# Last attention chunk in two stretches of 256 queries, and the quantizer on VectorE in each batch's fourth chunk

**Profiler page.** One profiled execution on the slowest core, in us unless ns is written; L12 is line 12 of the kernel. 1 busy time (PEld: TensorE's weight loads), 2 busy tenths in 40 slices (PEclk: granted clock), 3 DMA queues, 4 the chain that ended last, 5 costly groups with the idle time before them and its releaser, 6 DMA issues.

```text
span 987.4 us, 23423 instructions; the slowest of 8 cores (982.3 to 987.4 us)
## 1 busy us (share of the span) xinstructions
PE 926.2 (94%) x8713; PEld 422.0 (43%) x8713; DVE 528.6 (54%) x1283; ACT 684.5 (69%) x710; POOL 224.0 (23%) x295
## 2 busy tenths in 40 slices
PE   2999999999999999999999999999999999999985
PEld 0444444444444433333444444444444444445542
DVE  0111188537874256543148738852787427776744
ACT  0136666777777799899744566777777779899840
POOL 5014322221212111212122322222212112121200
PEclk9999999999999999999999999999999999998988
DMA  9999542510143042311242341242423201133111
GB/s 117 144 169 204 73 64 35 147 56 18 43 94 97 10 57 46 84 54 40 48 68 42 90 125 34 60 112 54 66 50 86 92 15 18 31 105 106 39 60 33
DMA packets 99694, 71.25 MB, mean 72 GB/s; under 512 B 70656, under 2 KB 89088, under 8 KB 99584
## 3 DMA queue, kind: packets, MB, share of 16 engines
q1 hardware_dynamic: 78768, 50.88, 21.3%
q0 software_dynamic: 20816, 18.88, 14.6%
HBM read 55.05 MB, written 16.78 MB: 73 GB/s over the span
## 4 chain that ended last, share of the span: by engine, by line
PE 78%; DMA 6%; ACT 5%; DVE 5%; issue 3%; POOL 2%; DVEq 1%; SPq 0%; POOLq 0%; ACTq 0%
PE ps L326 47%; PE ps L659 16%; PE ps L543 15%; DMA WV<-wvt 4%; ACT PT L572 4%; DMA QT<-QB 1%; DVE OS L706 1%; DVEq L790 1%; DVE SM L791 1%; POOL PT L588 0%; DVE SM L797 0%; DVE Z L773 0%; DVE SM L702 0%; ACT Q L867 0%; POOL WK L150 0%
## 5 line engine op out<-in xcount | busy, mean ns | idle before, releaser
L572 ACT ACTIVATE PT<-ps,SM 128x1024 bf16<-128x1024 f32 (+2 forms) x576 | 586.8, 1065 | 159.4 <-PE ps L543 156.7
L588 POOL TENSOR_TENSOR PT<-PT,MASK 128x256 bf16<-128x256 bf16 (+1 forms) x192 | 159.4, 838 | 506.8 <-ACT PT L572 506.7
L659 PE MATMUL ps<-VX,PT 128*128 128x65 bf16 x4352 | 235.5, 195 | 12.1 <-DVE OS L706 9.3
L659 PEld LDWEIGHTS ps<-VX,PT 128*128 128x128 bf16 x4352 | 179.5, 98 | 155.7 <-issue 113.9
L543 PE MATMUL ps<-QO,KT 64*128 64x512 bf16 (+2 forms) x1744 | 193.2, 304 | 12.5 <-ACT PT L572 10.9
L326 PE MATMUL ps<-XT,WK 128*128 128x512 bf16 x512 | 128.8, 382 | 18.0 <-DMA XT<-xt 18.0
L326 PE MATMUL ps<-W,QT 128*128 128x512 bf16 x512 | 137.7, 387 | 5.8 <-DMA QT<-QB 5.5
L326 PE MATMUL ps<-WO,QO 128*128 128x512 bf16 x512 | 134.5, 378 | 3.4 <-issue 1.6
L543 PEld LDWEIGHTS ps<-QO,KT 64*128 64x128 bf16 x1744 | 59.2, 95 | 183.7 <-issue 178.1
L326 PE MATMUL ps<-XT,WQ 128*128 128x512 bf16 x512 | 129.3, 380 | 0.4 <-DMA WQ<-wqt 0.4
L326 PE MATMUL ps<-WV,XT 128*128 128x512 bf16 x512 | 126.0, 378 | 1.6 <-DMA WV<-wvt 1.6
(11 more groups left out here) (56 smaller groups left out, 569.9 us busy)
## 6 DMA issues: line engine op xcount, KB each, us to landing
Z<-x SPq DMA_DIRECT2D x32, 512.0 KB, 4.6
y<-Z SPq DMA_DIRECT2D x31, 512.0 KB, 2.7
XT<-xt POOLq DMA_DIRECT2D x7, 1024.0 KB, 12.0
WK<-wkt POOLq DMA_DIRECT2D x4, 512.0 KB, 22.6
WQ<-wqt POOLq DMA_DIRECT2D x4, 512.0 KB, 25.6
WV<-wvt POOLq DMA_DIRECT2D x2, 1024.0 KB, 42.7
WO<-wot POOLq DMA_DIRECT2D x1, 2048.0 KB, 71.4
W<-w8t POOLq DMA_DIRECT2D x1, 2048.0 KB, 85.4
```

The lines of the kernel that those rows point to most:

```text
L572: emit("s", lambda eng: eng.activation(dst, src, AF.Exp, bias=EB, scale=0.125).then_inc(sem["s"], 1))
L588: emit("g", lambda eng: eng.tensor_tensor(blk, blk, msk, ALU.mult).then_inc(sem["m"], 1))
L659: last = eng.matmul(ps[:, o_at + s_ * o_head + q * 65: o_at + s_ * o_head + q * 65 + 65], PT[:, pt0 + s_ * 512 + c0: pt0 + s_ * 512 + c0 + ...
```

**Timings so far.**

- median of 3 runs: 991.94 us (988.67 to 992.06)
- profiled execution, its own time: 989.07 us
- its span, slowest core: 987.4 us (other cores from 982.3)
- TensorE matmul busy: 926.2 us (94%)
- ScalarE busy: 684.5 us (69%)
- VectorE busy: 528.6 us (54%)
- GpSimd busy: 224.0 us (23%)
- chain that ended last: PE 78%, DMA 6%, ACT 5%, DVE 5%

**Reference program.**

```python
# x: (16, 2048, 1024) f32; 16 heads of 64; causal attention
Q, K, V = (split_heads(x @ W.T) for W in (WQ, WK, WV))
scores  = where(causal, Q @ K^T / 8, NEG)
out     = merge_heads(softmax(scores) @ V) @ WO.T
x = layernorm(x + out)
# FFN: rms norm, per-row int8 quantization, integer weights
xn = rms_norm(x)
s  = 127 / max(absmax_row(xn), 1e-5)
xq = clip(round(xn * s), -128, 127) / s
x = layernorm(x + xq @ (w_int8 * weight_scale).T + bias)
```

**Change tried.** The last chunk has two stretches of 256 queries, with tiles 28 and 29 in the first and 30 and 31 in the second; only 28 and 29 are filled in during attention, and 30 and 31 stand behind it. When the chunk index is 3 or 7, the quantizer is a VectorE instruction and its follow-ups are queued at once. In the last chunk the filler of one gap is at most 600 ns, and the count of gaps is no longer cut by 8. The bank for a filler that is run out of turn is never the one that is open. The warm-up matmuls are counted by how many of the last blocks remain.

```diff
         def open_bank(fl):
-            n = min((0, 1), key=lambda k: bank_time[k])
+            held = st["open"][1] if st["open"] is not None else None
+            n = min((k for k in (0, 1) if k != held),
+                    key=lambda k: bank_time[k])
...
-        subs += [(NCH - 1, 0, 2), (NCH - 1, 2, 1), (NCH - 1, 3, 1)]
+        subs += [(NCH - 1, 0, 2), (NCH - 1, 2, 2)]
...
-            su = g if g < NCH - 1 else g + max(0, r - 1)
+            su = g if g < NCH - 1 else g + r // 2
...
         def quant(n):
...
+            if state["g"] % 4 == 3:
+
+                bg.insert(0, (1000.0, lambda: quant_v(n)))
+                return
             wait("s", tok_sm[n])
...
+            quantized(n, 2200.0)
+
+        def quant_v(n):
+            if n:
+                wait("v", tok_qt8[n - 1])
+
+            def f(eng):
+                eng.drain()
+                eng.tensor_scalar(
+                    Q16[:, :], zt(n), sm(n, 13, 14), sm(n, 14, 15), ALU.mult,
+                    ALU.add).then_inc(sem["v"], 1)
+            emit("v", f)
+            tok_q16[n] = bump("v")
+            quantized(n, 0.0)
+
+        def quantized(n, ns):
             def integers():
...
-            later(2200.0, lambda: bg.insert(0, (400.0, integers)))
+            later(ns, lambda: bg.insert(0, (400.0, integers)))
...
-            later(2500.0, queue_resid)
+            later(ns + 300.0, queue_resid)
...
-                tiles = [4 * g, 4 * g + 1, 4 * g + 2]
-                mine += behind(tiles)
+                mine += behind([4 * g, 4 * g + 1])
...
-            gaps = [2 * len(pairs[g]) - (8 if g == NCH - 1 else 0)]
+            gaps = [2 * len(pairs[g])]
 
             def gap():
-                fill(left() / max(1, gaps[0]))
+                ns = left() / max(1, gaps[0])
+                if g == NCH - 1:
+
+
+                    ns = min(ns, 600.0)
+                fill(ns)
...
-        main.extend(behind([4 * NCH - 1]))
+        last_two = behind([4 * NCH - 2, 4 * NCH - 1])
+        main.extend(last_two)
...
-                if main and idle[0] < (12 if len(main) > 2 else 57):
+
+
+                most = {8: 8, 4: 38, 2: 44}.get(
+                    sum(fl in last_two for fl in main), 0)
+                if idle[0] < most:
```

More of the change, by code:

```diff
@@ L488, in build_nc @@
                     kinds = ["d0", "d1", "d2"] + list(range(first_k))
-                elif nq == 2:
+                else:
                     kinds = ["e"] + list(range(0, first_k, 2))
-                else:
-                    kinds = ["f"] + list(range(first_k % 4, first_k, 4))
                 for kd in kinds:
@@ L503, in s_matmuls @@
             k0 = 4 * (g % 4) + q0
[L504 to L508, removed]
             if nq == 2:
@@ L563, in emit_s @@
             s0 = (u % 2) * 1024
-            if kd in ("d2", "e", "f"):
-                c0, nc_ = {"d2": (256, 256), "e": (0, 384),
-                           "f": (0, 128 * len(mm))}[kd]
+            if kd in ("d2", "e"):
+                c0, nc_ = (256, 256) if kd == "d2" else (0, 384)
                 dst = ap(PT, pt0 + c0, (4096, 128), (512, 2), (1, nc_))
@@ L578, in emit_s @@
                           + 60.0 + 1.97 * cols)
-            if kd in ("d0", "d1", "d2", "e", "f"):
+            if kd in ("d0", "d1", "d2", "e"):
                 wait("g", tok_exp[u], tok_consts2[0])
                 m0, step_, nb = {"d0": (0, 128, 1), "d1": (0, 128, 2),
-                                 "d2": (256, 128, 1), "e": (0, 256, 2),
-                                 "f": (0, 128, 1)}[kd]
+                                 "d2": (256, 128, 1), "e": (0, 256, 2)}[kd]
                 blk = ap(PT, pt0 + m0, (4096, 128), (512, 2), (step_, nb),
@@ L600, in pv_lists @@
                 return [(k0, 1, 128)], [(k0, 0, 0), (k0 + 1, 1, 256)]
[L601 to L605, removed]
             if nq == 2:
```

**Effect.** About level: a run takes 0.17% less time than it did.

The kernel took 988.33 us (median of 17 runs, lowest 986.78) against 989.91 us before (median of 17), a ratio of 0.9983 with a 95% interval of 0.9976 to 0.9990. By the ratio that is 1.7 us less, within 0.5%, where 6 us less were forecast. The ratios compare fast executions alone; some executions of any kernel are slow, with one or both dies at a lower clock. The profiled execution has spans of 981.8 to 986.9 us on the eight cores.

What follows compares the result with a forecast made beforehand. ScalarE was taken to set the pace where the change acts, with TensorE filled to a similar level. About 3.5 us off the last chunk net and 3 us off the fourth, taken as 6 from about 991, gave 985.5 us, range 979 to 992.

Steps and rivals of the forecast that it cites:

- The end of the attention: Last chunk: TensorE and ScalarE both lose about 9 to 10 us, so the last P·V ends near 946, not 955.7.
- Scores: Score matmuls: the wider stretch saves TensorE nothing, four 256-column matmuls occupying it as long as eight 128-column ones.
- The first batch's fourth chunk: There 4 x 1.24 = 5 us leave ScalarE and TensorE idles some 9 us; counted as 3 us saved.
- The tail: After the last P·V: tile 31's quantizer waits for tile 30's transpose, about 20 us; its FFN starts 5 to 7 later.
- The quantizer in the last chunk: Seven quantizers of 1.24 us leave ScalarE within the last chunk, one of them to the tail: 8.7 us.
- The strongest way to the other side: Less filler per gap: clock at 1.2 GHz over more of the end, tail costs 10 us; about 995 us; slower 0.13.

**Why the prediction was wrong.**

The measured outcome, 1.7 us less instead of 6, has one main cause: two tiles behind the attention make the tail 9.8 us longer (31.8 to 41.6 us), nearly all of the 10.4 us that the last chunk gained before its last P·V. VectorE, which serves both tiles in one queue, is the limit found there: with eight of its reductions left out the tail fell to 36.7 us, and with one step of tile 31 put ahead of a wait for tile 30, nothing left out, to 38.9 us. With the quantizer's move alone, stretches as before, the kernel took 980.2 us against 989.2 (ratio 0.9913); with the stretches alone 987.6 against 989.2 (ratio 0.9994). So the wide stretches gain nothing that the times can tell by themselves, and with them 6.9 of the quantizer's 8.6 us are lost.

The forecast took 3.5 us off the last chunk and the tail together and 3 us off the first batch's fourth chunk, called the sum 6 where it is 6.5, and took it from 991 us where the kernel before took 989.9. These slips are small. What was missing is the tail: it cost 9.8 us where the forecast had 5 to 7.

**The end of the attention: right, but partly by luck.** The forecast was that ScalarE and TensorE lose 9 to 10 us of work there and the last P·V moves from 955.7 to 946 us. On the slowest core it ended at 945.5, and over the cores the last chunk took 10.4 us less, or about 9 in three later profiles of kernels that are the same up to there. But the argument, that the work goes and the time follows, leaves out a stall that the change brings. In the second half TensorE stood 3.0 us at an FFN block whose transpose had not landed, and the granted clock then read 0.57 from 920 to 925 us on that core. With the FFN blocks of the last chunk placed 2.5 us later in the plan and nothing else touched, the second half took 68.7 us instead of 73.3 and the kernel 982.8 us against 988.7 (ratio 0.9938). So the last chunk could have gained 14.6 us, and one block's place in the order cost 4.4 us of the kernel's time by the ratios. A saving that was put too low and a stall that was not seen came out near the forecast together.

**Scores: read so, not tested alone.** The reading was that four matmuls of 256 columns hold TensorE as long as eight of 128 (0.33 us each in the trace before). No run changed the width without the tiles. What the wide stretches gained, 11.5 us alone, is by the rows of the kernel before tile 30's Wo and FFN moved out of the attention, with the wait and the low clock beside them; that split was argued and not measured.

**The first batch's fourth chunk: right.** Forecast 3 us, measured 2.6 us (138.8 to 136.2), and the whole of it is the quantizer's: with the quantizer alone it is 136.1, with the stretches alone 138.8. The 0.6 us given back in the three chunks after it were not in the sum. VectorE was to have room at 55 to 62% busy; its three rows say 38 to 62%, which changes nothing. The Trainium skill, in "Trainium Architecture — The Big Picture", section "The five engines, in one table", lists simple arithmetic as what ScalarE is not for, with VectorE up to about 3 times as fast per element. The trace agrees in direction: 0.81 us on VectorE against 1.24 us on ScalarE, a factor of 1.5.

**The tail: the step that failed.** The forecast was that tile 31's quantizer waits for tile 30's transpose, about 20 us after the last P·V, that 4.8 us of quantizer, integers and transpose follow, and that FFN of tile 31 so starts 5 to 7 us later than it did. It started 11.7 us later (30.7 us after the last P·V against 19.0). On the slowest core tile 30's transpose let its FFN begin 21.7 us after the last P·V, not 20; VectorE let tile 31's quantizer go 1.1 us after that; and from there to FFN were 7.9 us, not 4.8. Tile 31's FFN then ran faster there (3.61 us instead of 5.30 before) and took 1.7 us back. The term was sized along one tile's chain, and VectorE was mentioned ("has both tiles' statistics to do") but put at nothing. But VectorE serves both tiles, and its queue is a chain of its own. From the first Wo eviction to the last scale before tile 31's quantizer were 8.5 us before, for one tile (960.9 to 969.4 us, VectorE busy for 6.9), and 16.8 us after, for two (951.3 to 968.2 us, busy for 14.8):

- Tile 31's quantizer came 8.9 us later than before (22.8 us after the last P·V instead of 13.9), released by VectorE's scales. With eight of its reductions left out, 4.8 us of work, this quantizer came 3.2 us earlier and the tail was 36.7 us instead of 41.6.
- Tile 31's integers came 4.2 us after its quantizer instead of 1.3, because VectorE was held ahead of them at the eviction of tile 30's FFN, its read of the finished block out of PSUM. With the integers put ahead of it the tail was 38.9 us, and the kernel 984.4 us against 989.2. This 2.7 us is also part of the 4.9 us of the run without reductions.

The Trainium skill, in "PSUM — Partial Sum Buffer", section "Engine vs sequencer instructions", calls VectorE's queue strict FIFO. The trace agrees: VectorE stood 2.21 us before the eviction, and for the last 1.5 us of them (969.57 to 971.05) the integers' input was ready.

Of the 9.8 us, 2.7 are shown to come from the second tile, by the run with the integers put ahead. The run without reductions shows that VectorE sets the tail's length, but four of its eight reductions are tile 31's, which stood in the tail before as well, so its 4.9 us are no share of the 9.8. How much of the rest is VectorE's queue and how much the second tile's transpose and matmuls no run separates.

**The quantizer in the last chunk: added, but not additive.** The forecast took its 8.7 us of ScalarE work and the moved blocks as one saving of 9 to 10 us. With the old stretches the quantizer alone saved 6.1 us there; with the wide ones it made the second half 1.7 us slower (73.3 against 71.6 us), since it moved the FFN block forward in the plan but not the tile's real arrival. The run with the FFN blocks placed later shows it: with the quantizer still on VectorE the second half took 68.7 us. By the ratios (0.9983 and 0.9913) the two parts together are 6.9 us worse than the quantizer by itself.

**The strongest way to the other side** named a tail of 10 us more and a lower clock in the last chunk, at 995 us. The tail did cost 9.8 us. The reason named for the clock, less filler per gap, was not what lowered it: on the slowest core it read 1.00 from 900 to 920 us and fell behind the stall. In the tail 20 more warm-up matmuls moved the low clock from tile 30's FFN to tile 31's and left the tail at 41.5 us. The 995 us stayed away because the attention ended 10 us earlier all the same.

**What to carry to other kernels.**

Before work is moved behind the last barrier, sum what every engine does there, not the one chain: a second tile in a tail costs what the engine serving both needs, here 8.5 us on VectorE for one tile and 16.8 us for two, plus each place where a ready instruction stands behind an unready one in its queue. When a step on a producer's side is moved or made quicker on paper, check where its consumer stands in the static order; a consumer placed 2.5 us too early cost 4.4 us here. And measure the parts of a bundle alone: one part was worth 8.6 us and the bundle 1.7.

**What the runs showed of the hardware.**

- The quantizer takes 0.81 us on VectorE, but 1.58 to 1.60 us in one place of the last chunk, the same on all eight cores. On each of them a GpSimd mask, 1.15 us long, had begun there 0.10 to 0.13 us before it (914.33 and 914.45 us on core 5). Where the quantizer began first, at 841.12 us on core 5, it took its 0.81 us, and the mask that began 0.16 us after it took 1.67 us instead of 1.15:

```profile
841.12 0.81 DVE L871 TENSOR_SCALAR Q<-Z,SM 128x1024 f16<-128x1024 f32 x1
841.28 1.67 POOL L581 TENSOR_TENSOR PT<-PT,MASK 128x512 bf16<-128x512 bf16 x1 [2.34 <-ACT PT L566]
```

- The Trainium skill, in "SBUF — State Buffer", section "SBUF: two separate sides", says that VectorE, in a perf mode that uses two ports or with two inputs in SBUF, and GpSimd share a port pair that whoever starts first holds for the whole instruction. Which mode the quantizer ran in no row shows. The traces agree in who is slowed. Full blocking would make the quantizer 1.03 + 0.81 = 1.84 us and the mask 0.65 + 1.15 = 1.80 us by these rows; 1.58 and 1.67 were measured, and times on GpSimd are rough in the profile.
- Warm-up matmuls up to the start of tile 30's FFN kept the granted clock at 1.00 through it (3.61 us instead of 5.93 on core 3), and after a wait of 2.43 us the next FFN took 5.30 us instead of 3.61. A wait of that length does not settle it: in the kernel before tile 31's FFN followed a wait of 2.5 us on every core, and it took 5.30 us on core 0 and 3.61 us on core 1.
